# Six down-weight loads spread among the expert tiles, a turned tile stored in quarters, and the wait for constants moved from ScalarE to VectorE

## The chip, the cores and the metric

One core of one Trainium2 chip runs the kernel. The metric is the device time of the program in microseconds (us); the span is the part of it from the first to the last instruction that the profiler recorded.

## What is computed

A block over 1024 tokens of width 512: layer norm, a gated projection of width 1376 in which half of the activations of each row are dropped, and a mixture of 16 experts (2 of them per token) with a shared expert, whose silu gates the result.

```python
def _L0_attn_ref(x, w_gate, w_up, w_down):
    s = jax.nn.silu(jnp.einsum('bsh,ih->bsi', x, w_gate))
    k = int(K_FACTOR * I)                      # half of 1376
    _, idx = jax.lax.top_k(-jnp.abs(s), k)     # the smallest of each row
    flat = flat.at[rows, idx].set(0.0)
    s = s * jnp.einsum('bsh,ih->bsi', x, w_up)
    return jnp.einsum('bsi,hi->bsh', s, w_down)
...
xn = _layernorm(x, axis=-1)
s = _L0_attn_ref(xn, w_gate, w_up, w_down)
g = _silu(_L0_ffn_ref(xn, router..., experts..., shared...))
x = x + s * g
```

Inside `_L0_ffn_ref` a router picks 2 of 16 experts per token; expert e gives `(silu(xt@w1+b1) * (xt@w2+b2)) @ w3 + b3`, weighted by its score; the shared expert has the same form.

## The kernel before, in words

Five instruction streams (TensorE as PE, VectorE as DVE, ScalarE as ACT, GpSimd as POOL, SyncE as SP) are written out by hand and meet only at semaphores. Each stream runs strictly in the order in which it is written, and SP issues nearly all of the DMAs, in the order of its stream. The 1024 tokens are 8 row tiles of 128. Large products are made as three matmuls each (`product3`, L1252 to L1256) of numbers split into a high part (written by ACT) and a low part (by DVE).

The program goes through these stages:

1. Start. SP loads x (L303) and the last piece of the gate weights, `wg_last` (L307). DVE takes row statistics and variances (`row_variances`, L805), ACT their square root (`ln_root`, L608, with `act.wait_ge(const_ready, 9)` ahead of the first one), DVE the scales and the normalised rows (L823). PE runs 13 warm-up matmuls on the constants that POOL writes (L1283), then transposes the normalised rows (L1264). ACT copies each transposed tile to its high part (`transposed_high`, L615), and between its first copies the four chunks of `wg_last` (L625); DVE makes the low parts (`transposed_low` L788, `last_low` L794).
2. Gate, shared-expert and up projections on PE, while DVE and ACT search each row's threshold. DVE masks each tile, multiplies it by the up projection and, for tiles 0 to 5, transposes it in blocks of 32 by 32 (`turn_blocks`, L1119).
3. A turned tile is written to DRAM in a block-permuted order (`store_turned`, L387: four DMAs of one 32-partition quarter each, in runs of 32 floats) and read back transposed (`load_turned`, L395: 640 KB and 48 KB). Tiles 6 and 7 are transposed on PE instead (`transpose_products`, L1405).
4. 16 expert tiles, j = 0 to 15, of 128 token slots each. PE does in a row `project_y(j-2)` (L1373, 128x512), `project_h(j)` (L1364, eight 128x128 products) and the transposes of tile j+2 (L1336). ACT does `copy_y(j-2)` (L706), `silu_h(j)` (L699), `copy_xgT(j+2)` (L687) and from j = 6 on `high_down(j-6)` (L712), the high part of one chunk of the down weights. `copy_y(j)` writes one of two buffers of `y_sb`, and first waits until the store of tile j-2 out of that buffer has landed (L705). DVE makes `hT(j)` (`mul_h`, L1138), for which `project_y(j)` waits. SP, for each j from 2 on, waits for `y_ready`, stores tile j-2 (`store_y`, L347), and loads weights of later tiles where the expert changes (L329, L332).
5. Down projection, row tile by row tile (t = 0 to 7): 11 chunks of three matmuls on PE, with the shared expert's second product (`shared_third`). POOL gathers the experts' results (`slot_y`, L551) once SP has seen every store of them land (`all_y_stored`, L446), DVE mixes them (`mix_experts`, L1190) and finishes the row tile (`finish`, L1207), and SP stores it.

The down weights (11 chunks: ten of 128 rows, one of 96) are loaded by `load_down_part` into `w_raw`, which is in use for the up projection until PE has done it. Before, there are four parts (4, 4, 2 and 1 chunks). SP issues the first two when the up projection is done, ahead of tile 0, and the other two after its work on tile 1:

```python
            sp.wait_ge(S["up_psum"], NT * NP_)
            load_down_part(0)
            load_down_part(1)
            LOADED_AT = {9: 0, 12: 1, 14: 2}
```

and, inside the loop over j, `if j == 1:` parts 2 and 3, `if j in LOADED_AT:` the load of that turned tile. Turned tiles 0 to 3 are stored before the loop; tile 4 is stored after `load_turned(3)`, when all expert results are stored, and tile 5 after row tile 0 is out.

## Time and profile before

| | us |
|---|---|
| median of 3 runs (range) | 296.62 (295.17 to 297.24) |
| the profiled execution | 296.58 |
| its span | 294.8 |
| PE busy in the span | 283.1 (96%) |
| DVE, ACT, POOL busy | 233.4, 136.9, 85.5 |
| expert tiles, first h product to last y product | 161.6 to 215.2 |
| down projection on PE | 215.36 to 291.7 |

The profile is of one execution. PE is the busiest engine in every stage, so time is gained where PE stands idle, or runs at its lower clock, and nowhere else. Times in rows are us from the start of the span. "PEclk" in a row is the share of full speed that was granted to TensorE.

### The profile page before, as it was taken

The numbers are of one execution on the slowest core, as the hardware profiler recorded it, in microseconds if no ns is written. First come the engines' busy times: TensorE is split into PE (matmuls) and PEld (weight loads), VectorE is DVE, ScalarE is ACT, GpSimd is POOL, SyncE is SP. The second block draws the span as 40 slices with busy tenths as digits, with TensorE's granted clock in tenths as the row PEclk, the third lists the DMA queues.
The fourth block names the chain that finished last, engine by engine and source line by source line (L and its number), as shares of the span: only waits on it lengthen the run. The fifth ranks groups of instructions, "written<-read, shape, count | busy, mean of one in ns | idle before, by whom it ended". The sixth has DMA issues, their size and how long they took to land.

```text
span 294.8 us, 4249 instructions
## 1 busy us (share of the span) xinstructions
PE 283.1 (96%) x1461; PEld 235.9 (80%) x1461; DVE 233.4 (79%) x478; ACT 136.9 (46%) x222; POOL 85.5 (29%) x82
## 2 busy tenths in 40 slices
PE   6699999999999999999999996999999999999995
PEld 6489887888788888888888984888768878778895
DVE  2999588899969999797999894498288296888882
ACT  2477465479297000486667423667592020222200
POOL 3008300068710112000001252260055155565500
PEclk9999999999999999999999997999999999999999
DMA  7918991000370034316668997996776989996631
GB/s 259 344 76 267 334 408 63 1 0 3 101 286 0 2 107 143 144 16 229 98 98 168 218 366 235 336 358 222 232 218 200 252 238 284 260 326 206 193 111 36
DMA packets 63672, 54.81 MB, mean 186 GB/s; under 512 B 36432, under 2 KB 46528, under 8 KB 63648
## 3 DMA queue, kind: packets, MB, share of 16 engines
q1 hardware_dynamic: 59232, 41.89, 46.8%
q0 software_dynamic: 4416, 12.63, 13.7%
q8 instruction: 12, 0.20, 0.3%
q14 instruction: 12, 0.10, 0.1%
HBM read 37.67 MB, written 16.83 MB: 185 GB/s over the span
## 4 chain that ended last, share of the span: by engine, by line
PE 86%; DMA 5%; DVE 5%; ACT 1%; issue 1%; SPq 1%; DVEq 0%; ACTq 0%
PE bank L1254 25%; PE bank L1256 24%; PE bank L1255 24%; PE bank L1364 7%; DMA slot_y<-y_sb 4%; PE bank L1373 3%; PE bank L1336 2%; DVE stats L802 1%; DMA s<-x 1%; PE bank L1411 1%; DVE xnT_low L788 1%; DVE mag_rows L823 1%; DVE w_low L794 1%; SPq L383 1%; ACT L613 0%
## 5 line engine op out<-in xcount | busy, mean ns | idle before, releaser
L1254 PE MATMUL bank<-w_high,xnT_high 128*128 128x512 f32 (+2 forms) x192 | 72.2, 376 | 1.6 <-DVE xnT_low L788 1.0
L1256 PE MATMUL bank<-w_high,xnT_low 128*128 128x512 f32 (+2 forms) x192 | 71.5, 372 | 0.0
L1255 PE MATMUL bank<-w_low,xnT_high 128*128 128x512 f32 (+2 forms) x192 | 71.5, 372 | 0.0
L1254 PEld LDWEIGHTS bank<-w_high,xnT_high 128*128 128x128 f32 x192 | 36.0, 188 | 8.8 <-DVE xnT_low L788 2.0
L600 ACT ACTIVATE act_junk<-mag_rows,cur 128x1376 bf16<-128x1376 f32 x25 | 36.1, 1443 | 12.4 <-DVE cur L991 6.6
L1255 PEld LDWEIGHTS bank<-w_low,xnT_high 128*128 128x128 f32 x192 | 36.1, 188 | 5.7
L1256 PEld LDWEIGHTS bank<-w_high,xnT_low 128*128 128x128 f32 x192 | 36.0, 188 | 5.5
L1254 PE MATMUL bank<-w_high,sdT_high 128*128 128x512 f32 (+3 forms) x99 | 37.0, 373 | 0.2 <-DVE sdT_low L1186 0.2
L1256 PE MATMUL bank<-w_high,sdT_low 128*128 128x512 f32 (+3 forms) x99 | 36.6, 369 | 0.0
L1255 PE MATMUL bank<-w_low,sdT_high 128*128 128x512 f32 (+3 forms) x99 | 36.5, 369 | 0.0
L766 ACT ACTIVATE mix_g<-mix_g 128x512 f32<-128x512 f32 x8 | 5.1, 632 | 50.1 <-DVE mix_g L1204 50.1
L523 POOL DMA_INDIRECT xg<-xn_rows,slot_token x8 | 9.2, 1149 | 63.7 <-PE bank L1336 48.5
L508 POOL DMA_INDIRECT slot_token_dram<-token_no,list_at x16 | 17.0, 1064 | 32.3 <-issue 32.3
L958 DVE TENSOR_SCALAR_CACHE_REDUCE work<-mag_rows,cur 128x1376 bf16<-128x1376 f32 x15 | 24.5, 1635 | 0.4
L1254 PEld LDWEIGHTS bank<-w_high,sdT_high 128*128 128x128 f32 (+1 forms) x99 | 18.6, 188 | 4.8 <-DVE sdT_low L1186 1.0
L538 POOL DMA_INDIRECT w<-expert_b,expert_k x16 | 16.6, 1039 | 19.9 <-SPq L440 15.3
L587 ACT ACTIVATE mag_rows<-s 128x1376 f32<-128x1376 f32 x8 | 10.8, 1356 | 23.9 <-DVE s L1062 23.4
L1256 PEld LDWEIGHTS bank<-w_high,sdT_low 128*128 128x128 f32 (+1 forms) x99 | 18.6, 188 | 3.6
L1255 PEld LDWEIGHTS bank<-w_low,sdT_high 128*128 128x128 f32 (+1 forms) x99 | 18.6, 188 | 3.4
L1373 PE MATMUL bank<-w,hT 128*128 128x512 f32 x32 | 17.6, 633 | 2.9 <-DVE hT L1138 2.8
L576 ACT ACTIVATE s<-bank 128x512 f32<-128x512 f32 (+1 forms) x24 | 13.2, 559 | 14.9 <-PE bank L1256 14.8
L1364 PEld LDWEIGHTS bank<-xgT,w_more 128*128 128x128 f32 x128 | 16.2, 198 | 4.4 <-issue 4.4
(203 smaller groups left out, 519.9 us busy)
## 6 DMA issues: line engine op xcount, KB each, us to landing
turned<-s SPq DMA_DIRECT2D x24, 172.0 KB, 4.5
slot_y<-y_sb SPq DMA_DIRECT2D x1, 4096.0 KB, 17.9
slot_y<-y_sb SPq DMA_DIRECT2D x16, 256.0 KB, 4.6
s<-turned SPq DMA_DIRECT2D x6, 640.0 KB, 5.3
s<-w_gate_t SPq DMA_DIRECT2D x2, 1024.0 KB, 11.6
xn_rows<-mag_rows SPq DMA_DIRECT2D x1, 2048.0 KB, 9.0
w_raw<-w_up_t SPq DMA_DIRECT2D x2, 1024.0 KB, 6.4
w<-expert_w SPq DMA_DIRECT2D x4, 512.0 KB, 4.3
```

Of the source, the lines that this page charges most:

```text
L508: pool.indirect_dma_start(out=slot_token_dram, out_offset=bass.IndirectOffsetOnAxis(ap=list_at[k][:, t:t + 1], axis=0), in_=token_no[:, t: ...
L523: pool.indirect_dma_start(out=xg_slots[j % 4], out_offset=None, in_=xn_rows, in_offset=bass.IndirectOffsetOnAxis(ap=slot_token[:, j:j + 1] ...
L538: pool.indirect_dma_start(out=bk[k][:, t % 2, :], out_offset=None, in_=expert_b3, in_offset=bass.IndirectOffsetOnAxis(ap=expert_k[k][:, t: ...
L576: nc.scalar.activation(s[:, t, a:b], gate_bank(n)[:, 0:b - a], ACT.Silu).then_inc(S["s_ready"], 1)
L587: nc.scalar.activation(mag[:, i, :], s[:, t, :], ACT.Abs, accum_out=sums[h][:, i:i + 1]).then_inc(S["mag_ready"], 1)
L600: nc.scalar.activation(act_junk[:], mag[:, i, :], ACT.Sign, bias=cur[h][:, 0, i:i + 1], scale=-1.0, accum_out=signs[h][:, i:i + 1]).then_i ...
L958: step(V.tensor_scalar(junk, mag[:, i, :], cur[h][:, 0, i:i + 1], None, ALU.is_le, ALU.add, accum_out=counted[h][:, i:i + 1]))
L1254: TE.matmul(dst, stat_high, mov_high, start=first, stop=False)
L1255: TE.matmul(dst, stat_high, mov_low, start=False, stop=False)
L1256: return TE.matmul(dst, stat_low, mov_high, start=False, stop=last)
L1364: ins = TE.matmul(bank[2 + b][:, m * P:(m + 1) * P], w12_slots[slot][:, (m * HC + k) * M:(m * HC + k + 1) * M], xgT[:, b, k * P:(k + 1) * ...
L1373: TE.matmul(bank[4 + b][:], hT[:, b, :], w3[:, slot, 0:H], start=True, stop=True).then_inc(S["y_psum"], 1)
```

## The change

It does six things.

- The down weights come in six parts (five of two chunks, one of the 96-row chunk). None is loaded before the expert tiles; they are issued at the end of SP's work on tiles 2, 4, 6, 8, 10 and 11 (`DOWN_AT`). `high_down(k)` waits for part k // 2.
- `load_turned(0)` moves from tile 9 to tile 10, `load_turned(1)` from tile 12 to tile 14, `load_turned(2)` from tile 14 to after the last `store_y`.
- Turned tile 4 is stored in quarters, one each in tiles 11 to 14. Turned tile 5 is stored where tile 4 was.
- `const_ready` is waited for by DVE in `row_variances(0)` and no longer by ACT in `ln_root(0)`.
- ACT copies all four chunks of `wg_last` before the first transposed tile, instead of two before and two behind.
- `transpose_products(6)` no longer waits for the split of row tile 5.

```diff
-        DOWN_PARTS = [(slice(0, P), slice(k, min(k + 4, IC - 1))) for k in range(0, IC - 1, 4)] + \
+        DOWN_PARTS = [(slice(0, P), slice(k, min(k + 2, IC - 1))) for k in range(0, IC - 1, 2)] + \
                      [(slice(0, I_LAST), slice(IC - 1, IC))]
...
+            def store_quarter(t, quarter):
+
+                sp.wait_ge(S["s_turned"], t + 1)
+                rows, q = turned[t * I:(t + 1) * I, :], quarter * BLOCK
+                sp.dma_start(rows[:, q:q + BLOCK].rearrange("(c a) b -> a c b", a=BLOCK),
+                             s[q:q + BLOCK, t, :].rearrange("p (c b) -> p c b", b=BLOCK)
+                             ).then_inc(turned_stored[t % 4], 16)
+
             def store_turned(t):
...
+                for quarter in range(P // BLOCK):
+                    store_quarter(t, quarter)
...
             sp.wait_ge(S["up_psum"], NT * NP_)
-            load_down_part(0)
-            load_down_part(1)
-            LOADED_AT = {9: 0, 12: 1, 14: 2}
+            DOWN_AT = {2: 0, 4: 1, 6: 2, 8: 3, 10: 4, 11: 5}
+            LOADED_AT = {10: 0, 14: 1}
...
-                if j == 1:
-                    load_down_part(2)
-                    load_down_part(3)
+                if j in DOWN_AT:
+                    load_down_part(DOWN_AT[j])
+                if 11 <= j < 15:
+                    store_quarter(4, j - 11)
                 if j in LOADED_AT:
                     load_turned(LOADED_AT[j])
...
                 store_y(last - 2 + b, b)
+            load_turned(2)
...
             load_turned(3)
-            store_turned(4)
+            store_turned(5)
...
-                if t + 5 < TURNED:
-                    store_turned(t + 5)
...
             def ln_root(b):
-                if b == 0:
-                    act.wait_ge(S["const_ready"], 9)
...
             for k in range(HC):
-                if k == 2:
-                    transposed_high(0)
                 nc.scalar.activation(proj(w_high)[:, k, I + E - LAST_COLS:], wg_last[:, k, :], ACT.Copy
                                      ).then_inc(S["w_high_ready"], 1)
-            transposed_high(1)
+            for t in range(2):
+                transposed_high(t)
...
-                act.wait_ge(down_w_loaded[k // 4 if k < IC - 1 else 3], 16)
+                act.wait_ge(down_w_loaded[k // 2 if k < IC - 1 else 5], 16)
...
                 first, end = BATCHES[b]
+                if b == 0:
+                    dve.wait_ge(S["const_ready"], 9)
...
                 for q in range(3):
-                    pe.wait_ge(S["sdT_split"], 3 * (t - 1) + q + 1)
+                    if t > TURNED:
+                        pe.wait_ge(S["sdT_split"], 3 * (t - 1) + q + 1)
```

At three places the order of instructions decides. The first is the start of ACT's stream, with what each instruction waits for. ACT_TABLE_LOAD brings in the function table that the square root (`ln<-mv,eps`) needs; `w_high<-s` are the chunks of `wg_last`, `xnT_high<-bank` the transposed tiles. Before:

```order
L613 ACT_TABLE_LOAD [waits ln_var]
L613 ACTIVATE ln<-mv,eps 128x2 [waits const_ready]
L625 ACTIVATE w_high<-s 128x368 [waits gate_w_loaded2]
L625 ACTIVATE w_high<-s 128x368
L617 ACTIVATE xnT_high<-bank 128x512 [waits xnT_psum]
L625 ACTIVATE w_high<-s 128x368 x2
L617 ACTIVATE xnT_high<-bank 128x512 [waits xnT_psum]
L613 ACTIVATE ln<-mv,eps 128x2 [waits ln_var]
```

And now:

```order
L613 ACT_TABLE_LOAD
L613 ACTIVATE ln<-mv,eps 128x2 [waits ln_var]
L623 ACTIVATE w_high<-s 128x368 [waits gate_w_loaded2]
L623 ACTIVATE w_high<-s 128x368 x3
L617 ACTIVATE xnT_high<-bank 128x512 [waits xnT_psum] x2
L613 ACTIVATE ln<-mv,eps 128x2 [waits ln_var]
```

With two waits in front of the square root, the compiled program had put one of them on the table load. With one wait left, the table load waits for nothing.

The second place is SP's stream from its work on tile 1 to the first store of an expert tile (before), and from that store on (now). `w_raw<-w_down_t` are the parts of the down weights, `slot_y<-y_sb` is the store of an expert tile. Before, with two parts of 128x4x512 standing a dozen rows above this:

```order
L329 ISA
L329 DMA w<-expert_w 128x1024
L337 UNCONDITIONAL_BRANCH
L383 DMA w_raw<-w_down_t 128x2x512
L383 DMA w_raw<-w_down_t 96x512
L341 COMPARE_AND_BRANCH [waits y_psum]
L341 UNCONDITIONAL_BRANCH
L343 COMPARE_AND_BRANCH
L332 ISA
L332 DMA w<-expert_w 128x512
L343 UNCONDITIONAL_BRANCH
L347 DMA slot_y<-y_sb 128x512 [waits y_ready]
```

And now:

```order
L332 DMA w<-expert_w 128x512
L343 UNCONDITIONAL_BRANCH
L347 DMA slot_y<-y_sb 128x512 [waits y_ready]
L335 COMPARE_AND_BRANCH [waits h_psum]
L335 UNCONDITIONAL_BRANCH
L337 COMPARE_AND_BRANCH
L329 ISA
L329 DMA w_more<-expert_w 128x1024
L337 UNCONDITIONAL_BRANCH
L383 DMA w_raw<-w_down_t 128x2x512
```

The first part of the down weights now stands behind the first store, not ahead of it. The loads on L329 and L332 are jumped over when the next tile has the same expert.

The third place is SP's work on tile 14, up to the store of tile 13. `turned<-s` is a quarter of a turned tile, `s<-turned` the load of one. Before:

```order
L329 DMA w_more<-expert_w 128x1024
L337 UNCONDITIONAL_BRANCH
L402 DMA s<-turned 128x10x128 [waits turned_stored3,turned_stored2]
L405 DMA s<-turned 96x128
L347 DMA slot_y<-y_sb 128x512 [waits y_ready,y_psum]
```

And now:

```order
L337 UNCONDITIONAL_BRANCH
L390 DMA turned<-s 32x43x32 [waits s_turned]
L405 DMA s<-turned 128x10x128 [waits turned_stored2,turned_stored1]
L408 DMA s<-turned 96x128
L347 DMA slot_y<-y_sb 128x512 [waits y_ready,y_psum]
```

The quarter now stands ahead of a load of the same size as before, and the store of tile 13 behind both.

## Rows read from the trace of the kernel before

**Rows 1.** The page: busy us, share of the span and instructions of each engine.

```profile
PE 283.1 (96%) x1461; PEld 235.9 (80%) x1461; DVE 233.4 (79%) x478; ACT 136.9 (46%) x222; POOL 85.5 (29%) x82
```

**Rows 2.** Waits of PE: engine, line, releaser: us in total, times, longest.

```profile
PE bank L1373 <- DVE hT L1138: 2.8, 1, 2.8
PE bank L1283 <- POOL before L486: 2.8, 1, 2.8
```

**Rows 3.** Stretches: length, busy us (and instructions) by engine, PEclk, DMA share, GB/s.

```profile
24.00:161.60 137.60, 137.59 (x643) 115.43 (x642) 120.83 (x286) 76.33 (x109) 31.84 (x25) 1.00 0.44 131
...
161.60:166.00 4.40, 4.40 (x41) 4.40 (x41) 3.12 (x8) 2.29 (x5) 0.96 (x1) 1.00 0.94 135
...
169.12:172.20 3.08, 3.08 (x24) 2.60 (x23) 3.01 (x4) 1.56 (x4) 1.30 (x1) 1.00 1.03 400
...
178.37:181.34 2.97, 0.16 (x2) 0.00 (x1) 0.41 (x2) 1.36 (x4) 0.96 (x1) 0.90 0.68 195
181.34:185.89 4.55, 4.55 (x23) 3.52 (x23) 4.01 (x15) 2.05 (x5) 0.00 (x0) 0.69 0.94 290
185.89:188.97 3.08, 3.08 (x24) 2.60 (x23) 0.35 (x1) 1.97 (x5) 0.96 (x1) 1.00 1.02 328
...
192.28:195.36 3.08, 3.08 (x25) 2.60 (x23) 3.08 (x4) 2.06 (x5) 2.08 (x1) 1.00 1.04 386
...
215.36:291.70 76.34, 76.34 (x367) 62.43 (x367) 57.27 (x83) 19.77 (x35) 33.73 (x31) 1.00 0.75 217
```

**Rows 4.** The chain of waits at tile 4: start us, us, what.

```profile
168.11 11.78 DMA slot_y<-y_sb
...
179.98 0.60 ACT y_sb L706
...
181.34 1.22 PE bank L1373
```

**Rows 5.** Timeline of ACT at the start: start us, us, instruction, idle before it.

```profile
5.84 1.28 ACT L613 ACT_TABLE_LOAD   x1 [5.84 <-DVE mv L809]
...
7.33 0.89 ACT L625 ACTIVATE w_high<-s 128x368 fp32r<-128x368 f32 x2
9.62 0.60 ACT L617 ACTIVATE xnT_high<-bank 128x512 fp32r<-128x512 f32 x1 [1.39 <-PE bank L1264]
```

**Rows 6.** Timeline of PE at the start.

```profile
2.76 5.02 PE L1283 MATMUL bank<-ident,ones 128*128 128x128 f32 x26 [2.76 <-POOL before L486]
8.93 1.11 PE L1264 MATMUL bank<-ident,mag_rows 128*128 128x128 f32 x8 [1.15 <-DVE mag_rows L823]
```

**Rows 7.** DMA issues of `wg_last` at the start: KB, us from issue to landing.

```profile
s<-gate_last SPq DMA_DIRECT2D x1, 736.0 KB, 5.1
```

**Rows 8.** Timeline of SP at the start.

```profile
1.29 0.46 SPq L307 DMA_DIRECT2D s<-gate_last  x1
```

**Rows 9.** DMA issues: stores of tiles 5, 10 and 13, issued at 187.74, 204.15 and 212.07.

```profile
slot_y<-y_sb SPq DMA_DIRECT2D x1, 256.0 KB, 6.7
...
slot_y<-y_sb SPq DMA_DIRECT2D x1, 256.0 KB, 2.2
...
slot_y<-y_sb SPq DMA_DIRECT2D x1, 256.0 KB, 4.6
```

**Rows 10.** Line 391, the quarters of turned tiles: SP's issue, ns min/median/max.

```profile
L391 SPq DMA_DIRECT2D turned<-s x24: 303/1062/4400, 137.7 to 246.8; - x24
```

**Rows 11.** Timeline of ACT behind the expert tiles.

```profile
216.78 0.60 ACT L706 ACTIVATE y_sb<-bank 128x512 f32<-128x512 f32 x1 [0.26 <-DMA slot_y<-y_sb]
```

**Rows 12.** Timeline of DVE behind the expert tiles.

```profile
220.16 2.29 DVE L1236 TENSOR_TENSOR shT_low<-shT,shT_high 128x2048 fp32r<-128x2048 f32 x1 [0.58 <-ACT shT_high L759]
...
232.96 0.75 DVE L1201 SCALAR_TENSOR_TENSOR mix_g<-xg,val,mix_g 128x512 f32<-128x512 f32 x1 [5.59 <-DMA xgT<-slot_y,slot_of]
...
242.12 0.69 DVE L1204 TENSOR_TENSOR mix_g<-mix_g,bank 128x512 f32<-128x512 f32 x1
```

**Rows 13.** Timeline of PE at the shared expert's product for row tile 3.

```profile
242.86 0.50 PE L1254 MATMUL bank<-sw_high,shT_high 128*128 128x512 f32 x1
```

More of the change, by code:

```diff
@@ L237, in gated_block_kernel @@
         names = """const_ready x_loaded0 x_loaded1 x_loaded2 router_loaded gate_w_loaded0 gate_w_loaded1 gate_w_loaded2 b3_loaded
-            up_w_loaded0 up_w_loaded1 up_w_loaded2 shared_loaded down_w_loaded0 down_w_loaded1 down_w_loaded2 down_w_loaded3
+            up_w_loaded0 up_w_loaded1 up_w_loaded2 shared_loaded down_w_loaded0 down_w_loaded1 down_w_loaded2 down_w_loaded3 down_w_loaded4 down_w_loaded5
             ln_var ln_root xn_ready xn_stored xnT_psum xnT_high_ready xnT_split w_high_ready w_split last_split
@@ L260, in gated_block_kernel @@
         gate_w_loaded = [S[f"gate_w_loaded{c}"] for c in range(NP_)]
-        down_w_loaded = [S[f"down_w_loaded{n}"] for n in range(4)]
+        down_w_loaded = [S[f"down_w_loaded{n}"] for n in range(6)]
         up_w_loaded = [S[f"up_w_loaded{c}"] for c in range(NP_)]
@@ L384, in load_down_part @@
                              ).then_inc(down_w_loaded[n], 16)
-            def store_turned(t):
-                sp.wait_ge(S["s_turned"], t + 1)
-                rows = turned[t * I:(t + 1) * I, :]
-                for q in range(0, P, BLOCK):
-                    sp.dma_start(rows[:, q:q + BLOCK].rearrange("(c a) b -> a c b", a=BLOCK),
-                                 s[q:q + BLOCK, t, :].rearrange("p (c b) -> p c b", b=BLOCK)
-                                 ).then_inc(turned_stored[t % 4], 16)
+            def store_quarter(t, quarter):
[4 more added lines that the diff above has]
+                             ).then_inc(turned_stored[t % 4], 16)
+            def store_turned(t):
+                for quarter in range(P // BLOCK):
+                    store_quarter(t, quarter)
             def load_turned(t):
```

## The prediction

> **What bounds the kernel now.** I read the page's head first: PE is busy 283.1 of 294.8 us [rows 1], so the most that any reordering can give is the 11.7 us in which PE stands idle, and what a lower clock costs. PE's waits come next, to see where those are: the two longest are 2.8 us for `hT` in front of L1373 and 2.8 us for constants at the start [rows 2]. Then the stretches, to see where nothing can be had: from 24.00 to 161.60 PE is busy 137.59 of 137.60 us, and in the whole down projection 76.34 of 76.34 us [rows 3]. What the change eases there gains nothing, and what comes earlier at 24 us comes earlier at 161.6 too.
>
> The wait for `hT` is worth more than its 2.8 us. Between 178.37 and 181.34 PE does almost nothing (0.16 of 2.97 us), and in the 4.55 us behind it, it does at a granted clock of 0.69 what it does in 3.08 us at full clock in the next stretch (23 and 24 matmuls) [rows 3]. The price is 2.97 + (4.55 - 3.08) = 4.44 us. The chain of waits names the cause: the store of expert tile 0 was issued at 168.11 and took 11.78 us; `copy_y(2)` on ACT, which needs its buffer, began at 179.98, and behind it on ACT stood `silu_h(4)`, behind that `hT(4)` on DVE and `project_y(4)` on PE [rows 4]. The same transfer takes 2.2 us when little else moves [rows 9]. Ahead of it on SP's queue stood all four parts of the down weights.
>
> At the start, the square root's table load begins at 5.84, when the variances are there, takes 1.28 us, and all that PE needs first hangs on it [rows 5].
>
> **The change part by part.**
>
> *The start.* The table load waits for nothing any more and has 5.8 us of idle ACT to run in, so the square root begins 1.28 us earlier. DVE's added wait costs nothing: all the constants are there at 2.76, when PE starts on them [rows 6], and DVE's variances come after 5 us. What is late next is PE's own warm-up, which ends at 2.76 + 5.02 = 7.78, while the transposes would be ready at 8.93 - 1.28 = 7.65 [rows 6]: 0.13 us are lost. The four chunks of `wg_last` now stand ahead of the first transposed tile. The chunk loads land at 1.29 + 5.1 = 6.4 [rows 7, 8], two take 0.89 us [rows 5], so four end by 6.4 + 1.7 = 8.1; the first transposed copy could begin 9.62 - 1.15 = 8.47 [rows 5]. They fit, with 0.3 us over. Sum: -1.15 us, bounds -1.28 and 0. Nothing on the way to the expert tiles swallows it, as PE idles nowhere on it [rows 3].
>
> *The down weights.* No part stands ahead of the store of tile 0, so the 4.44 us go if no later store is held up. How long may one take? The stores of tiles 5 and 6 took 6.7 us each [rows 9] without a wait of PE; that of tile 0 would have done no harm if it had been 2.97 us shorter, so the limit lies near 11.78 - 2.97 = 8.8 us. In tiles 4 to 9, where 6.7 was measured, three parts of 512 KB come in addition. At the best rate seen (400 GB/s [rows 3]) one takes 1.3 us. With one part ahead a store takes 8.0, with two 9.3 us. Against that, the stall itself crowded the weight loads of tiles 8 and 9 together, as SP had waited with the first until the stall was over; they are spread now. I take one part ahead: under the limit, price nothing; bounds 0 and the whole 4.44 us again. `high_down` is covered: each part is issued four tiles (4 x 3.08 = 12.3 us) ahead of its first use, more than the first store took in the worst crowd [rows 4].
>
> The tiles that moved 328 to 386 GB/s [rows 3] will ask for 413 to 471, as 512 KB in two tiles (6.16 us) are 85 GB/s; at 400 GB/s five such tiles (15.4 us) pile up 0.5 to 2.7 us of queue on top of 6.7, which is the same 7.2 to 9.4 by another way.
>
> The Trainium skill ("DMA: Bandwidth & Descriptors", Specifications) gives about 358 GB/s as a core's limit at its HBM. By that figure the same five tiles would pile up 2.4 to 4.9 us on 6.7, which is over the limit, and the first rival below would happen. The trace does not agree with the figure: 400 GB/s went through in 169.12 to 172.20 [rows 3].
>
> *The turned tiles.* `load_turned(0)` is needed at the end of the expert tiles, five tiles after its new place. `load_turned(2)` goes out behind the store of tile 15 instead of tile 12, some three tiles later; DVE idles 5.59 us up to 232.96 [rows 12], just behind the product that needs this load, which covers what may be late. Tile 5 is stored where tile 4 was, earlier than before. The quarters of tile 4 add to tiles 11 to 14 what I think is the one cost. A quarter's issue holds SP for 0.30 to 4.4 us, median 1.06 [rows 10], and all later stores stand behind it. While turned tiles were being stored, the DMA engines were 0.94 busy for 135 GB/s [rows 3]: 172 KB cost 1.3 us of all of them, three times what their bytes would.
>
> By the Trainium skill ("DMA: Bandwidth & Descriptors", Specifications) runs under 512 bytes do not reach line rate; these are of 128. The row agrees, and by both this move is dear for its bytes. A quarter at line rate would take 0.4 us and this term nearly vanish.
>
> The last quarter stands just ahead of `load_turned(1)` and the store of tile 13, which had one such load ahead of it before and took 4.6 us [rows 9]. That store was already what `copy_y(15)` waited for, by 0.26 us [rows 11]. So any delay d goes on: first through ACT to `sw3_high` and `shT_high`, whose low part ends at 220.16 + 2.29 = 222.45 [rows 12], 0.55 us before PE is through row tile 0 (215.36 + 7.64 = 223.0); and through the store of tile 15, the gather, and the mix of row tile 0, which begins at 232.96 only when the gather lands. From there DVE's chain runs through to the mix of row tile 1, done at 242.12 + 0.69 = 242.81 [rows 12], and PE begins the product that needs it at 242.86 [rows 13]. There is no slack, so a delay d costs about d. From the quarter, 1.3 us of DMA less what drains before the store is issued, 0.3 to 1.3; from SP's issue, 0 to 1.06. I take d = 0.9; bounds 0 and 2.4.
>
> *The wait in `transpose_products(6)`* was never the last one: PE does not idle in that stage [rows 3]. Nothing; and the last row tiles are PE's own time as before.
>
> Sum: -1.15 - 4.44 + 0.9 = -4.69 on the profiled execution's 296.58 us, of which 294.8 are the span. It lies 0.04 us under the median of the three runs, so no correction is made: 291.9 us.
>
> **The rivals.**
>
> 1. *The stall moves.* With the parts among the tiles, stores of tiles 5 to 9 queue behind two parts and a tile's weights, take over 8.8 us, and ACT waits again. For: 6.7 us already, without any part, at 1.02 to 1.04 DMA share [rows 3, 9]. Against: the parts are half as large and two tiles apart. It would give back between 2.97 and 4.44 us: 294.9 to 296.3. By the Trainium skill's figure above, this is the outcome.
> 2. *SP is blocked (slower).* A quarter's issue has taken 4.4 us when gathers filled the queue [rows 10]. Four of them, one a tile, on top of some 0.7 us of SP's other work, against 3.08 us a tile, put the store of tile 15 late by 4 x (4.4 + 0.7 - 3.08) = 8.1 us, and with it the gather and PE: 291.0 + 8.1 = 299.1, and over 299.6 with another half us at `load_turned(1)`. The point from which it makes the kernel slower is 5.6 / 4 = 1.4 us of delay a tile, that is 3.8 us an issue. Against: the shortest issue was 0.30 us and the median 1.06 [rows 10] in sets of four; single ones are a tile apart.
> 3. *No gain at the start.* The loads of `wg_last` land later than I worked out, or ACT's four copies hold up the first transposed tile; the 1.15 us are lost: 293.0. For: only 0.3 us over. Against: ACT did not idle ahead of L625 [rows 5].
> 4. *The end costs nothing.* The quarters drain before the store of tile 13: 291.0.
>
> **How the numbers follow.** The forecast 0.60, rival 1 0.16, rival 2 0.06, rival 3 0.07, rival 4 0.11. What a measurement of this kernel can tell from no change is about 1%: 293.65 and 299.6 are the marks. Forecast, rival 4 and most of rival 3 lie under the first, and a small part of rival 1: 0.77 faster. Rival 1, a corner of the forecast with d at its bound and of rival 3: 0.18 the same. Rival 2, where it is full: 0.05 slower. The range reaches down to 290.2 (rival 4 with a full 1.28 at the start and 0.5 for the spread of runs) and up to 294.9, the mild end of rival 1.
>
> **What would show each step.** The start: a table load before 5 us on ACT, the square root at about 5.85, the first transposes at about 7.8. The stall: stores of tiles 0 and 1 land in under 5 us, no wait of PE for `hT`, PEclk 1.00 throughout. The stores of tiles 4 to 9 under 8.8 us. The end: `copy_y(15)` waits about 1 us for its store, and PE waits about that long in front of the shared expert's product for row tile 0 or 3. I am wrong if PE waits for `hT` at a later tile, if a quarter's issue on SP takes over 2 us in tiles 11 to 14, or if the expert tiles end less than 4 us earlier, counted from the end of the up projection.

## The result, and the profile after

The changed kernel took 295.33 us (median of 19 runs) where the kernel before, on the same chip, took 299.72 (19 runs). The ratio is 0.9945, with a 95% interval of 0.9921 to 0.9968: on 296.6 us that is 1.6 us less (0.9 to 2.3), where 4.7 were forecast. The ratio leaves out the runs that lie over 1.5% above the fastest of their kernel, of which the kernel before had more (one of the changed kernel's took 721.1 us), so it lies nearer to 1 than the two medians. The result is within 1% of no change: some 295.0 us by the ratio, where 291.9 were forecast and 294.9 was the upper end of the range. The profiled execution took 295.0 us, 1.6 less than that of before.

First PE's waits, as in [rows 2] (engine, line, releaser: us in total, times, longest). The wait for `hT` is gone, and one for the shared expert's operand has come:

```profile
PE bank L1284 <- POOL before L488: 2.8, 1, 2.8
PE bank L1255 <- DVE shT_low L1237: 1.9, 1, 1.9
```

Then the stretches that answer to [rows 3], columns as there: the projections, the expert tiles, the whole down projection ("the tail" from here on), and in it two pieces of equal length behind the new wait:

```profile
24.00:161.32 137.32, 137.30 (x641) 115.12 (x641) 120.44 (x285) 76.02 (x109) 31.60 (x25) 1.00 0.44 130
161.32:210.63 49.31, 49.08 (x347) 40.73 (x346) 37.60 (x61) 28.86 (x59) 14.30 (x10) 1.00 0.93 286
210.63:290.01 79.38, 77.48 (x367) 63.83 (x367) 57.21 (x83) 19.76 (x35) 33.78 (x32) 0.98 0.78 220
220.60:224.00 3.40, 3.40 (x8) 2.71 (x9) 2.93 (x5) 0.00 (x0) 1.80 (x2) 0.50 1.06 312
224.00:227.40 3.40, 3.40 (x16) 2.74 (x15) 0.95 (x2) 1.57 (x3) 2.31 (x3) 1.00 1.09 338
```

The expert tiles take 49.31 us. Before they took 215.36 - 161.60 = 53.76, so they are 4.45 us shorter, PE is busy 49.08 of the 49.31 and its clock is full. The tail takes 79.38 where PE had 76.34 [rows 3]: 3.0 us more. The first h product comes at 161.32 instead of 161.60: 0.3 less. So -0.3 - 4.45 + 3.0 = -1.7, which is what came out. In 220.60 to 224.00 PEclk is 0.50, that is 1.2 GHz, and 8 matmuls stand where the next piece has 16: half of the 3.40 us, 1.7, is lost there. With the wait of 1.9 that makes 3.6 us. The tail without any long wait is 75.7 to 75.9 us (e12 and e4 in the table below), 0.5 to 0.7 less than in the kernel before, so 3.0 are left of them.

The chain of waits shows where the tail's time went (start us, us, what):

```profile
210.50 4.19 DMA slot_y<-y_sb
214.77 0.60 ACT y_sb L705
215.37 0.95 ACT sw_high L757
216.32 1.81 ACT shT_high L758
218.15 2.30 DVE shT_low L1237
220.50 0.77 PE bank L1255
```

It is the path that the prediction named, from the store of tile 13 through `copy_y(15)` and `shT_high` to `shT_low`. Why the store goes out at 210.50 is on SP's timeline, in its work on tile 14:

```profile
207.20 0.31 SPq L390 DMA_DIRECT2D turned<-s  x1
207.62 1.92 SPq L405 DMA_DIRECT2D s<-turned  x1
209.59 0.82 SPq L408 DMA_DIRECT2D s<-turned  x1
210.50 6.24 SPq L347 DMA_DIRECT2D slot_y<-y_sb  x3
```

and on ACT's, where `copy_y(13)` was done at 208.20:

```profile
207.60 0.60 ACT L705 ACTIVATE y_sb<-bank 128x512 f32<-128x512 f32 x1 [0.28 <-DMA slot_y<-y_sb]
```

The quarter cost SP 0.31 us, but issuing the two DMAs of `load_turned(1)` took 2.8 us, until 210.41, so the store went out 2.3 us after its data was there. In the kernel before SP issued a load of the same size at this place from 210.21 to 211.40, in 1.2 us, and was through with it 0.6 us before `copy_y(13)` was done (SP, then ACT):

```profile
210.21 0.38 SPq L402 DMA_DIRECT2D s<-turned  x1
210.64 0.76 SPq L405 DMA_DIRECT2D s<-turned  x1
```

```profile
211.39 0.60 ACT L706 ACTIVATE y_sb<-bank 128x512 f32<-128x512 f32 x1
```

Last the start, which answers to [rows 5, 6]: ACT, then PE.

```profile
0.79 1.28 ACT L613 ACT_TABLE_LOAD   x1 [0.79 <-PEq L1506]
6.41 1.71 ACT L623 ACTIVATE w_high<-s 128x368 fp32r<-128x368 f32 x4 [0.31 <-DMA s<-gate_last]
```

```profile
2.76 5.91 PE L1284 MATMUL bank<-ident,ones 128*128 128x128 f32 x26 [2.76 <-POOL before L488]
8.46 1.27 PE L1265 MATMUL bank<-ident,mag_rows 128*128 128x128 f32 x8
```

The table load is done at 2.07 and the four chunks are copied without a hold. But the 26 passes of the warm-up took 5.91 us, not 5.02: they start 0.21 us apart to the last, where in the kernel before the distance fell to 0.11 us at 6.7 us. So the transposes begin at 8.46 instead of the 7.78 worked out. (The profile has no clock record of these first microseconds; the distance of equal passes shows the level.)

### The profile page after: what moved, and what is told of

It reads as the page before. It is cut to its first block, busy times and chain, and to the rows that moved or that the text cites. A ratio compares the mean times of both kernels' runs of the same rounds, so it can differ in the third digit from the quotient of the medians.

```text
span 293.1 us, 4251 instructions
## 1 busy us (share of the span) xinstructions
PE 283.5 (97%) x1461; PEld 237.5 (81%) x1461; DVE 233.8 (80%) x478; ACT 136.7 (47%) x222; POOL 83.7 (29%) x82
## 4 chain that ended last, share of the span: by engine, by line
PE 90%; DVE 4%; ACT 2%; DMA 1%; POOL 1%; issue 0%; POOLq 0%; ACTq 0%
PE bank L1255 23%; PE bank L1256 23%; PE bank L1257 23%; PE bank L1365 10%; PE bank L1374 5%; PE bank L1337 2%; PE bank L1284 2%; DMA slot_y<-y_sb 1%; DVE xnT_low L787 1%; DVE stats L801 1%; PE bank L1413 1%; DVE shT_low L1237 1%; ACT shT_high L758 1%; DVE w_low L793 0%; ACT L578 0%
## 5 line engine op out<-in xcount | busy, mean ns | idle before, releaser
L540 POOL DMA_INDIRECT w<-expert_b,expert_k x16 | 15.5, 967 | 23.2 <-SPq L443 18.6
L525 POOL DMA_INDIRECT xg_more<-xn_rows,slot_token x8 | 11.2, 1404 | 27.1 <-PE bank L1337 14.8
L1365 PEld LDWEIGHTS bank<-xgT,w_more 128*128 128x128 f32 x128 | 15.6, 192 | 3.8 <-issue 3.8
```

The source lines that it names most:

```text
L525: pool.indirect_dma_start(out=xg_slots[j % 4], out_offset=None, in_=xn_rows, in_offset=bass.IndirectOffsetOnAxis(ap=slot_token[:, j:j + 1] ...
L540: pool.indirect_dma_start(out=bk[k][:, t % 2, :], out_offset=None, in_=expert_b3, in_offset=bass.IndirectOffsetOnAxis(ap=expert_k[k][:, t: ...
L1365: ins = TE.matmul(bank[2 + b][:, m * P:(m + 1) * P], w12_slots[slot][:, (m * HC + k) * M:(m * HC + k + 1) * M], xgT[:, b, k * P:(k + 1) * ...
```

## The experiments

"Parts" are the six parts at their new places, "start" the two edits at the start, "moves" those of the turned tiles with PE's wait that goes. First h product, expert tiles (from there to the first product of the tail) and tail (to the end of the last matmul) are read from PE's timeline of each run's one profile, in us. Ratios are to the kernel before on the same chip, with their 95% intervals. e1 to e4 ran on one chip with one set of runs of the kernel before, e5 to e8, e9 to e12, e13 to e16 and e17 to e18 likewise.

| kernel | first h | expert tiles | tail | ratio |
|---|---|---|---|---|
| before | 161.60 | 53.76 | 76.35 | 1 |
| before again (e11) | 161.54 | 53.99 | 77.91 | one run, 298.3 us |
| start (e12) | 161.11 | 51.21 | 75.68 | 0.9950 (0.9898 to 1.0003) |
| moves (e10) | 161.85 | 53.19 | 77.27 | 1.0031 (0.9984 to 1.0078) |
| parts (e4) | 161.64 | 49.77 | 75.88 | 0.9897 (0.9792 to 1.0002) |
| parts (e13) | 161.70 | 50.53 | 80.18 | 0.9993 (0.9948 to 1.0039) |
| start and parts (e7) | 160.47 | 50.78 | 82.35 | 0.9899 (0.9857 to 0.9942) |
| start and parts (e14) | 160.26 | 50.62 | 78.32 | 0.9912 (0.9865 to 0.9959) |
| changed | 161.32 | 49.31 | 79.38 | 0.9945 (0.9921 to 0.9968) |
| changed (e15) | 160.53 | 49.40 | 78.77 | 0.9964 (0.9921 to 1.0008) |
| changed, warm-up of 11 (e6) | 160.44 | 50.56 | 78.21 | one run, 294.2 us |
| changed, no quarters (e2) | 160.33 | 49.88 | 79.77 | 0.9890 (0.9831 to 0.9950) |
| changed, `load_turned(1)` at 12 (e1) | 160.60 | 53.29 | 76.89 | 0.9966 (0.9924 to 1.0009) |
| changed, `load_turned(1)` at 15 (e5) | 161.10 | 51.01 | 79.35 | 0.9900 (0.9864 to 0.9937) |
| changed, shared first (e3) | 160.35 | 50.02 | 77.83 | 0.9888 (0.9819 to 0.9957) |
| shared first, load at 15, warm-up of 11 (e8) | 160.72 | 51.30 | 78.53 | 0.9886 (0.9840 to 0.9932) |
| shared first, warm-up of 11 (e16) | 160.40 | 50.86 | 79.22 | 0.9946 (0.9905 to 0.9986) |
| five tiles turned (e9) | 160.42 | 51.96 | 78.16 | 0.9857 (0.9790 to 0.9924) |
| five tiles turned (e18) | 160.55 | 50.78 | 77.15 | 0.9907 (0.9868 to 0.9947) |
| no down weights loaded (e17) | 161.69 | 49.32 | 79.43 | 0.9916 (0.9865 to 0.9968) |

**Is it `load_turned(1)` in tile 14?** e1 and e5 move it.

```diff
-            LOADED_AT = {10: 0, 14: 1}
+            LOADED_AT = {10: 0, 12: 1}
```

> The changed kernel, with the load of turned tile 1 in tile 12 again instead of tile 14; the quarters stay in tiles 11 to 14. Theory A (in tile 14 the load's issue holds SP for 2.7 us, so the store of tile 13 goes out late, and through copy_y(15) and shT_low it makes PE wait 1.9 us and run at half clock for 3.4 us): the store of tile 13 is issued about 2.5 us earlier, copy_y(15) waits under 0.7 us, PE does not wait for shT_low, and the time falls by about 3 us, from 295.3 to 292.3. Rival B (the quarters' and parts' traffic makes that store slow, whatever stands ahead of it on SP): the store is issued earlier but takes over 6 us, PE still waits over 1 us, and the time stays at 294.5 to 295.5.

The stall moved. The load held SP in tile 12, the store of tile 11 was issued at 206.53, ACT waited for it with `copy_y(13)`, and PE waited 3.5 us for `hT`. SP's timeline, then ACT's:

```profile
202.78 1.83 SPq L405 DMA_DIRECT2D s<-turned  x1
204.65 1.51 SPq L408 DMA_DIRECT2D s<-turned  x1
206.53 0.35 SPq L347 DMA_DIRECT2D slot_y<-y_sb  x1
```

```profile
211.22 0.60 ACT L705 ACTIVATE y_sb<-bank 128x512 f32<-128x512 f32 x1 [3.66 <-DMA slot_y<-y_sb]
```

e5 has it at 15:

> The changed kernel with the load of turned tile 1 one step later on SP: behind the store of tile 13 (in tile 15) instead of ahead of it. The transfers are the same, only their order on SP differs. Theory A (the store of tile 13 is late because SP is held, in its order, by the issue of that load): the store of tile 13 is issued within 0.7 us of copy_y(13)'s end (2.3 us in the changed kernel), copy_y(15) waits under 1 us, PE waits under 0.5 us for shT_low and stays at full clock: about 3 us faster than the changed kernel in a profile of the same start, 292 to 293 as the median. Theory D (the DMA queues are so full at the end of the tiles that a store is late wherever it stands): the store goes out in time but takes over 6 us, and PE still waits.

The store of tile 13 was in time, but those of tiles 14 and 15 went out at 217.4, and PE waited 2.0 us for the mix of row tile 1 that hangs on them:

```profile
PE bank L1255 <- DVE mix_g L1205: 2.0, 1, 2.0
```

Here it was not the load that held SP: its issue took 1.2 us and was over at 212.55, and the two copies were done by 213.98. In the chain of waits SP then stands 3.95 us between two instructions, with nothing in the profile that it waited for:

```profile
213.15 0.02 SPq L443
213.17 3.95 issue
217.12 0.04 SPq L445
```

The same gap, 2.3 to 4.1 us long, is in all eight profiles of kernels with both the parts and the quarters; in the twelve others, e2 and e10 with one of the two among them, it is 0.1. In the changed kernel (3.9 us, and 3.7 in e15) it let the store of tile 14 out at 215.8, though `copy_y(14)` was done at 211.8. What SP did there stays open. So e1 and e5 show that the wait for `shT_low` comes from the load's place in tile 14; what e5 lost in its stead is no effect of the load's issue.

**Is it the quarters?** e2 leaves them out and stores tiles 4 and 5 where the kernel before did.

```diff
-                if 11 <= j < 15:
-                    store_quarter(4, j - 11)
...
-            store_turned(5)
+            store_turned(4)
...
+                if t + 5 < TURNED:
+                    store_turned(t + 5)
```

> The changed kernel with turned tiles 4 and 5 stored where they were before the change; the load of turned tile 1 stays in tile 14. Theory A: SP is still held by that load, the store of tile 13 is issued at most 0.5 us earlier, PE still waits about 1.5 us for shT_low: 294.5 to 295.3. Rival B (the quarters): the wait goes, 292.3.

`copy_y(15)` still waited 2.15 us and PE 1.1 for `shT_low`; the load took 1.95 us of SP instead of 2.8. As far as one profile shows, the quarters are the smaller share. With tile 5 stored late again, PE also waited 1.2 us for it at row tile 5.

**Does `shT_low` have to wait for that store?** e3 puts its split ahead of `copy_y(15)`, with three lines moved up on ACT.

```diff
             for b in range(2):
+                if b == 1:
+                    act.wait_ge(S["s_masked"], NT)
+                    nc.scalar.activation(sw3_high[:], sw3[:], ACT.Copy).then_inc(S["z_high_ready"], 1)
+                    nc.scalar.activation(shT_high[:], shT[:], ACT.Copy).then_inc(S["z_high_ready"], 1)
                 copy_y(n_extra * 2 + (FULL - 2 + b), b, n_extra * 16 + (FULL_PAIRS - 1) * 16)
```

> The changed kernel, with ACT's two copies for the shared expert (sw3_high, shT_high) ahead of copy_y(15) instead of behind it; no transfer is moved. Theory A: PE no longer waits in front of the shared product of row tile 0, and its clock does not fall there; the late store of tile 15 remains, so PE waits instead for the mix, about 1.5 us at the shared product of row tile 3: the time falls by 1.5 to 2 us, to 293.5. If the wait of PE is not a matter of copy_y(15), it stays at 1.9 us and the time at 295.3.

The wait for `shT_low` is gone and the clock stays full; 0.9 us are left for the mix, the second path that the prediction named, and 0.8 for turned tile 4. e8 joins this to the load at 15 and a warm-up of 11:

> The changed kernel with three mends: the load of turned tile 1 behind the store of tile 13, ACT's two copies for the shared expert ahead of copy_y(15), and 11 warm-up matmuls. Theory A: the first transposes at 7.65, no wait of PE for shT_low or hT over 0.5 us, and at most 1 us for the mix: 291 to 292, the fastest so far. Theory D: PE waits over 1.5 us for the mix at the shared product of row tile 3, 293 to 294.

The mix waited 1.8 us: the two repairs don't add up. `copy_y(15)`, behind the shared expert's copies now, began at 215.82 without a wait, and SP's gap (3.5 us) let the last two stores out at 216.9 and 217.5.

**The start.** e6 is the changed kernel with a shorter warm-up; e12 is the kernel before with the start alone.

```diff
-    WARM = 13
+    WARM = 11
```

> The changed kernel with 11 warm-up matmuls instead of 13. Theory S (the first transposes wait for the warm-up where the clock rises late; 26 passes at half clock end at 8.46): whatever the clock does, 22 passes end by 2.76 + 22 x 0.213 = 7.45, so the transposes begin at 7.65 when the rows are ready, and the first h product at 160.3 to 160.4 instead of 161.3, unless the clock rises later than 8.9 for want of the two warm-up matmuls; then the first products are slower and it begins at 160.5 to 161.

> The kernel before with the start alone changed (the wait for constants on DVE, the four chunks ahead of the first transposed tile). My theory: the table load is done before 5 us; the transposes start at 7.6 to 7.8 if the clock rises before 7.6 us and at 8.4 to 8.5 if it rises later, so the first h product comes 1.25 or 0.3 to 0.5 us earlier than in the profile of before; ratio 0.995 to 1.0. Rival (the start is swallowed on the way to the expert tiles): the first h product at 161.6 either way.

PE's timeline of e12, then of e8, where the warm-up has 22 passes:

```profile
2.76 5.92 PE L1282 MATMUL bank<-ident,ones 128*128 128x128 f32 x26 [2.76 <-POOL before L486]
8.46 1.12 PE L1263 MATMUL bank<-ident,mag_rows 128*128 128x128 f32 x8
```

```profile
2.76 5.06 PE L1285 MATMUL bank<-ident,ones 128*128 128x128 f32 x22 [2.76 <-POOL before L488]
7.71 1.46 PE L1266 MATMUL bank<-ident,mag_rows 128*128 128x128 f32 x8
```

26 passes take 4.6 to 5.1 us in e3, e14, e15 and before, and 5.9 in e5, e12 and the first profile of the changed kernel, where all 26 are 0.21 us apart. With 22 the transposes begin at 7.7 also where no pass is faster, as in e8; in e6 they began at 7.71. The start is worth 0.3 to 0.5 us or 1.0 to 1.3 by the execution.

e12 tells something else. Its store of tile 0 took 11.0 us, PE waited for `hT`, and the clock stayed full:

```profile
179.67 1.12 PE L1372 MATMUL bank<-w,hT 128*128 128x512 f32 x2 [1.63 <-DVE hT L1137]
```

```profile
179.90:184.50 4.60, 4.60 (x32) 3.64 (x32) 4.15 (x16) 3.06 (x7) 0.95 (x1) 1.00 1.02 329
```

There the stall made the expert tiles 51.21 us, 1.9 more than the changed kernel's 49.31. The 4.44 of [rows 3] are its price where the clock falls behind it, as it did again in e10 and e11: there the stage took 3.9 and 4.7 us more than the changed kernel's.

**One part at a time.** Each has some hunks of the diff shown ahead and the rest as before: the parts `DOWN_PARTS`, `DOWN_AT` and `k // 2` (e4, e13), with the start also those of `ln_root`, `wg_last` and `row_variances` (e7, e14), the moves alone `store_quarter`, `LOADED_AT`, `load_turned(2)`, `store_turned(5)` and PE's wait (e10). e11 is the kernel before again, e15 the changed one. An example, from e4:

```diff
+            DOWN_AT = {2: 0, 4: 1, 6: 2, 8: 3, 10: 4, 11: 5}
             LOADED_AT = {9: 0, 12: 1, 14: 2}
```

> The kernel before with the six parts of the down weights among the tiles as the only change. Theory A: the stall at tile 4 goes (4.4 us), the end stays as before, no wait of PE over 0.5 us behind the start: 296.6 - 4.4 = 292.2, faster than the whole change. Rival C (the parts themselves make the expert stores late up to the last one): PE waits 1 to 2 us at the end here too, 294 to 295.

> The kernel before with the start and the six parts, as in the change, but the turned tiles stored and loaded as before. Theory A (what the change gives back at the end comes from moving the turned tiles' stores and loads): the profile has no wait of PE over 0.6 us behind the start, the tail from the first down product to the last matmul is 76 us (79.4 in the changed kernel), and the time is 291 to 292 where no store stalls, 1 to 2 us under the changed kernel as a median. Theory D: the tail is over 78 us here too.

> The kernel before with only the moves of the turned tiles: tile 4 in quarters at tiles 11 to 14, tile 5 stored where tile 4 was, the loads at tiles 10 and 14 and behind the last store, and the wait of the last PE transposes gone. Old parts, old start. My theory: the stall at tile 4 stays (hT 2 to 3 us in most runs), the tail costs 1 to 3 us more than before, but the wait for sdT_low at row tile 5 cannot come, so the runs spread less: a median of 297 to 299, upper end under 302. Rival (the spread of before has nothing to do with tile 5): upper end as before, 303 to 306.

> The kernel before once more, for a second execution of it. My theory: what differs from the first one's 296.6 is the start within 1.3 us, the stall at tile 4 (2 to 6 us with its low clock), and a wait of PE for sdT_low at row tile 5 of 0 to 4 us with a low clock behind it where it comes. Rival: the time differs evenly over all stages.

> The six parts alone once more, beside the next three kernels and the same runs of the kernel before. Theory A (the stall at tile 4 is worth in most executions what the profile of before showed): a ratio of 0.985, that is 4.4 us less. Theory B (it is worth 1.9 us where PE's clock stays up behind the wait, as in the run of the start alone, and 4.4 where it falls): 0.988 to 0.992.

> The start on top of the parts. If the start is worth 0.3 to 1.3 us by the moment at which the clock rises: 0.001 to 0.004 under the ratio of the parts alone. Rival (it is swallowed): the same ratio.

> The changed kernel: start, parts and the moves of the turned tiles. Theory: the moves cost 1 to 3 us in the end (a late store of tile 13, a wait for shT_low), so 0.003 to 0.010 over the ratio of start and parts. Rival (only the one profile had this): the same ratio as start and parts, and no wait for shT_low in this profile.

e13 missed what both theories expected, and the start on top of it (e14) brought more than the 0.1 to 0.4% expected. The expert tiles of e13 were 3.2 us shorter than those of before, and its tail 3.8 us longer. PE's longest wait in it, 1.6 us, is for turned tile 5: stored when row tile 0 is out, read back, split by ACT and DVE (1.1 us for the mix and 0.5 for turned tile 4 come in addition). e11's longer tail has 1.1 us for turned tile 4 and 0.6 for the mix, and no wait for tile 5; e7's tail was over 78 us, as its theory D had it. The kernel before already ended this chain with nothing to spare. SP's issue of the four quarters and ACT's split in the kernel before:

```profile
239.54 8.78 SPq L391 DMA_DIRECT2D turned<-s  x4
```

```profile
259.97 1.57 ACT L750 ACTIVATE sdT_high<-s 128x512 fp32r<-128x512 f32 x3 [1.00 <-DMA s<-turned]
```

ACT waited 1.00 us for the load, and PE not at all, but the first low part was done at 261.34 and PE's transposes began at 261.48. In e13, ACT, then PE:

```profile
260.68 1.56 ACT L748 ACTIVATE sdT_high<-s 128x512 fp32r<-128x512 f32 x3 [2.65 <-DMA s<-turned]
```

```profile
262.18 1.53 PE L1409 MATMUL bank<-ident,s 128*128 128x128 f32 x11 [1.59 <-DVE sdT_low L1184]
```

The chain of waits of e13, from the second of its quarters on:

```profile
238.89 5.79 SPq L391
...
246.65 6.65 DMA turned<-s
...
253.72 6.93 DMA s<-turned
260.68 0.64 ACT sdT_high L748
```

At this place PE waited 0 us in e4, the same kernel as e13, 0.9 in e14, 1.6 in e13 and 3.3 in e7, whose profiled run took 298.6 us; with the moves, in none of the profiles. That PE comes earlier is not enough for the wait, as the chain starts with row tile 0 and comes earlier too: in e4 the tail began 3.95 us earlier than before and took 75.88 us. What differs is how long the chain takes. From the first quarter's issue to ACT's first split it is 20.4 us in the kernel before and 20.3 in e4, but 22.6 in e13 and 22.7 in e14. SP issued the four quarters in 8.8 and 8.7 us in the first two, in 10.6 and 11.5 in the last two. Why the issue takes longer in one execution than in another is not shown.

So the moves take this chain, which has nothing to spare, off PE's path, and cost the waits of the tail's beginning: in e10, 1.1 us for `shT_low`, in e15, 1.6, with SP held 2.7 us by the same load. They leave the one for turned tile 4 at row tile 4 (0.95 us in e15). By the ratios of e13 to e15, which ran side by side, the start is worth 0.8% and the moves cost 0.5%, each with an uncertainty of some 0.65%. e10's longest run was 301.8 us and that of before 306.9, as expected; with 12 and 23 runs I build nothing on it.

**Why is the gain given back?** e17 loads no down weights at all, so that neither the stall nor their 2.75 MB exist; e18 repeats e9, with one round trip through DRAM less (tile 5 is transposed on PE).

```diff
-            load_down_part(0)
-            load_down_part(1)
...
                 gather_tokens(j)
+                if 4 <= j < 4 + IC:
+                    k = j - 4
+                    pool.wait_ge(S["up_psum"], NT * NP_)
+                    pool.memset(down(w_raw)[0:P if k < IC - 1 else I_LAST, k, :], 0.5).then_inc(down_w_loaded[0], 1)
```

> The kernel before without the 2.75 MB of down weights: no part is loaded, GpSimd fills each chunk with a constant behind its gather instead, so the down projection multiplies by a constant. Old start, old places of the turned tiles. Theory C (the DMA engines have hardly any slack from the first expert tile to the middle of the down projection, so what PE gains in the expert tiles it waits for later): with 2.75 MB less the expert stage takes 49.3 to 49.8 us and the tail 75.7 to 76.4 with no wait for sdT_low, mix_g or shT_low over 0.5 us; 289 to 290 us, a ratio of 0.97 to 0.98. Rival D (the tail's waits come from the order on SP and ACT, not from bytes): the expert stage the same, but the tail 78 us or more with such waits, 291 to 293 us, a ratio of 0.985 to 0.99.

```diff
-    WARM = 13
+    WARM = 11
-    TURNED = 6
+    TURNED = 5
...
-            LOADED_AT = {9: 0, 12: 1, 14: 2}
+            LOADED_AT = {9: 0, 12: 1}
...
+            load_turned(2)
...
+                    if t > TURNED:
+                        pe.wait_ge(S["sdT_split"], 3 * (t - 1) + q + 1)
```

(with start, parts and e3's three lines)

> The start and the six parts as in the changed kernel, but no quarters among the expert tiles: five tiles are turned through DRAM instead of six, tile 5 is transposed on PE (about 1.5 us of PE more, the price of three transposing steps). The load of turned tile 0 stands at tile 9, that of tile 1 at tile 12, that of tile 2 behind the last store, the shared expert's split ahead of the copy of tile 15, and the warm-up has 11 matmuls. My theory (SP and the DMA queues are what the end pays for, and the round trip of tile 5 has no slack): no wait of PE for sdT_low at row tile 5, 1 us or less of waits behind the expert tiles, a median of 292 to 293.5 and no run over 296. Rival (only PE's work counts, the waits are chance): the 1.5 us more come on top, a median of 295 to 296.5.

> Start and parts, five tiles turned through DRAM instead of six, the shared expert's split ahead of the copy of tile 15 and 11 warm-up matmuls, once more. Theory C: one round trip less (some 1.4 MB, of them 0.7 in runs of 128 bytes) pays more than PE's 1.5 us: a ratio of 0.983 to 0.989. Rival D: that of start and parts plus 1.5 us, 0.995 or more.

e17 sinks theory C as it was put: the expert tiles took 49.32 us, and the tail still 79.43, with a wait of PE of 2.4 us for turned tile 5 (and 0.8 for tile 4); the chain took 23.4 us. The wait comes without the bytes of the down weights too. What moves in the tail itself is left: the stretch up to the place, in before, e13, e17 and e18 (columns as in [rows 3]):

```profile
250.40:266.40 16.00, 16.00 (x74) 12.49 (x73) 13.86 (x21) 4.35 (x9) 8.85 (x8) 1.00 0.92 288
```

```profile
229.20:247.20 18.00, 16.92 (x73) 13.33 (x72) 11.50 (x17) 2.72 (x5) 8.57 (x8) 1.00 0.96 241
247.20:263.20 16.00, 13.91 (x64) 10.64 (x62) 12.42 (x20) 4.28 (x8) 8.60 (x8) 1.00 1.03 283
```

```profile
246.00:262.00 16.00, 12.81 (x60) 9.89 (x59) 11.66 (x19) 4.28 (x8) 8.57 (x8) 1.00 0.99 284
```

```profile
246.30:262.30 16.00, 16.00 (x82) 13.28 (x81) 14.04 (x21) 4.24 (x9) 8.55 (x8) 1.00 0.70 203
```

In the last 16 us before the place the DMA engines are 0.92 to 1.03 busy where tile 5 makes its way, and 0.70 where it doesn't. As they are 0.92 busy in the kernel before as well, where PE did not wait, that the tail's own traffic makes the chain late is argued and not shown. In e18 PE waits for nothing in the tail beyond 0.2 us, and 77.15 less 1.4 us for one more transposed tile (L1411's 11 matmuls take 1.36) is 75.8, about what e12's tail took. Its ratio of 0.9907 lies between what the two theories expected, that of e9 in C's range; e9's median of 293.9 us and longest run of 295.9 fit its own theory but for 0.4 us. The tail of e9 is a microsecond longer for another reason: PE had waited 1.9 us for `hT` just ahead of it, and the granted clock was 0.50 in 212.00 to 214.00.

e16 joins e3's lines and the warm-up of 11, the two repairs that had looked best:

> The changed kernel with the shared expert's split ahead of the copy of tile 15 and 11 warm-up matmuls: the two things that the experiments pointed to. Theory: no wait for shT_low, a mix that waits 1 us, transposes at 7.7 us whenever the clock rises; 0.004 to 0.008 under the ratio of the changed kernel, a median of 293 to 294. Rival (the late store costs the same by the mix): the ratio of the changed kernel.

It did not come out so. Its load took 1.7 us of SP, SP's gap 4.1, the stores of tiles 14 and 15 went out at 216.7 and 217.3, and the mix waited 1.6 us; turned tile 2 cost another 1.0. That is the rival's outcome. e9 and e18 are the versions that I would keep: medians of 293.9 and 293.6 us, where the changed kernel's were 295.3 and 295.1; as they ran on other occasions and the intervals overlap, that they beat the changed kernel is likely and not shown.

## Why the prediction was wrong, step by step

Two terms of the sum missed, and in the profile they make up the 3 us between 291.9 and 295.0: the end cost 3.0 us instead of 0.9, and the start gave 0.3 us instead of 1.15.

*The start.* Mechanism right, size by chance of the execution: -0.3 in the first profile, -1.1 in e15, against -1.15. The step that missed is the end of the warm-up at 7.78, taken from an execution whose clock had risen at 6.7 us.

*The stall at tile 4.* It is gone at that place in every profile with the parts; the expert tiles took 49.3 to 50.9 us in all of these but e1, e5, e8 and e9 (51.0 to 53.3), where a later store was held up instead. In the changed kernel's two profiles PE does not wait for `hT` at all (0.8 us in e6, which differs only in the warm-up), so the first rival did not happen; its 294.9 to 296.3 us hold the result for another reason. The slowest of the stores of tiles 4 to 9 whose landing the profile shows took 7.9 us (8.1 in e15), as worked out with one part ahead of it, and 398 to 412 GB/s went through from 181 to 196 us. The 4.44 us are not one price, though: 1.9 in e12, where the clock stayed up, and 3.9 to 4.7 in before, e10 and e11.

*The end.* This step failed by its size. The path was right and d mis-sized. `copy_y(15)` began 4.14 us after the first product of the tail instead of 1.42 [rows 11], so d was 2.7, over the bound of 2.4, where 0.9 was taken; less 0.55 of slack 2.2 were due, and PE waited 1.9. The price was set on the quarter, which cost 0.31 us, and the load behind it was taken as free because a load had stood there before; its issue took 2.8 us of SP instead of 1.2. The clock then fell, which cost 1.7 us more and had no term in the sum; in e15 the same wait of 1.6 us came without.

*The wait in `transpose_products(6)`: "Nothing; and the last row tiles are PE's own time as before".* The reason given here was wrong too, though it is not what the changed kernel lost. That PE idled nowhere in the tail was read as slack behind PE; the chain of turned tile 5 had come with none. Without the moves it is the last one as soon as it takes longer: shown by e13, e14 and e17, in which PE waited 0.9 to 2.4 us at that place. So -4.44 was not the parts' gain by themselves (0.9897 and 0.9993 are 3.1 and 0.2 us), and the moves are not only the cost that the sum has them as.

The lower end of the range does not add up either: rival 4 with 1.28 at the start and 0.5 for the spread is 290.4, not 290.2.

None of the three signs named as proof of error (a wait for `hT`, a quarter's issue of over 2 us, expert tiles less than 4 us shorter) appeared: all three looked at the stage that was changed, and PE lost its time at the start and behind it. The second rival's engine was the right one, with another instruction and no net loss.

What stays open: how many of an execution's 1 to 4 us in the tail come from which wait, since each profile shows another mixture; what decides how long SP takes to issue a DMA; and what SP does in its gap ahead of the last two stores.

## What to carry to other kernels

When a stall is taken out in front of a stage in which the main engine never waits, look there for what arrives just in time: a consumer's helper that waits even 1 us for a DMA says that the gain can be given back. A queue engine that issues stores on the critical path should not issue a large load ahead of one, also where such a load has stood there without harm, and moving that load can make another store late instead, as in e1. And take the price of a stall from more than one execution if the clock falls behind it.

## What the runs showed of the hardware

SP's issue of the same 688 KB load (two DMAs) took 1.2 us in the kernel before and 1.2 (e5) to 3.4 us (e1) in the changed orders: an issue is not a fixed cost, and everything behind it on the engine pays. With the DMA engines 0.96 busy in 229.20 to 247.20 of e13 only 241 GB/s went through, while in 169.12 to 172.20 of before 400 did [rows 3]. That stretch of e13 has the 128-byte runs of turned tile 5. The Trainium skill ("DMA: Bandwidth & Descriptors", Specifications) puts the least transfer for line rate at 512 bytes, and the trace agrees.

TensorE's clock did not follow the wait's length: it fell to 1.2 GHz behind waits of 1.9 us (changed, e9), 2.0 (e10), 2.8 (before), 3.0 (e11) and 3.5 (e1), and stayed at 2.4 GHz behind 1.6 (e12, e15) but also behind 2.0 (e5) and 2.4 (e17). At the start, with the same warm-up, the 26 passes took 4.6 to 5.9 us.
